# Grouped attention: float32 values with low halves from GpSimd, a folded maximum, and a new order of the steps

### What is the reference?

```python
q = (hidden_states @ Wq + bq).reshape(b, s, NH, HD).transpose(0, 2, 1, 3)
k = (encoder_hidden_states @ Wk + bk).reshape(b, se, NKV, HD).transpose(0, 2, 1, 3)
v = (encoder_hidden_states @ Wv + bv).reshape(b, se, NKV, HD).transpose(0, 2, 1, 3)
k = jnp.repeat(k, GROUPS, axis=1)
v = jnp.repeat(v, GROUPS, axis=1)
q = _rmsnorm(q, qn_w)
k = _rmsnorm(k, kn_w)
scale = 1.0 / np.sqrt(HD).astype(np.float32)
scores = jnp.einsum('bhsd,bhed->bhse', q, k) * scale
scores = scores + attention_mask[:, None, :, :]
probs = jax.nn.softmax(scores.astype(jnp.float32), axis=-1).astype(q.dtype)
out = jnp.einsum('bhse,bhed->bhsd', probs, v)
```

### What does the change do?

The values are copied from PSUM in float32 to `gc_vf`, two units deep; their high halves are read in place as a bfloat16 view of every second element, and GpSimd computes the low halves into `gc_vl`, which VectorE did before. VectorE folds the two halves of the running maximum into one tile of 224 columns, so TensorE makes two transposes of it where it made four, and the reduction reads half as much. The maximum is spread over the partitions by transposes of a broadcast operand in place of matmuls with the identity. The first group of values now stands before the maximum on TensorE, and the third group of squares before the last third of the weighted sum; VectorE takes its second and third group of keys and the variance earlier, GpSimd the inverse root. The branch `VIEWS = False`, which was not in use, is removed.

```diff
--- before.py
+++ after.py
@@ -1676,7 +1674,8 @@
         valid = env.sb(ctx, "gc_valid", [P, NTT], F32)
         kh = env.sb(ctx, "gc_kh", [P, 2, NP], BF16)
         kl = env.sb(ctx, "gc_kl", [P, 2, NP], BF16)
-        vb = env.sb(ctx, "gc_vb", [P, GKV, NTT, VW], BF16)
+        vf = env.sb(ctx, "gc_vf", [P, 2, NTT, GD + 2], F32)
+        vl = env.sb(ctx, "gc_vl", [P, 2, NTT, GD], BF16)
         s = env.sb(ctx, "gc_s", [P, 2, NTT, QN], F32)
         pl = env.sb(ctx, "gc_pl", [P, 2, NTT, QN], BF16)
         kvar = env.sb(ctx, "gc_kvar", [P, 2, NTT], F32)
@@ -1686,21 +1685,15 @@
         orow = env.sb(ctx, "gc_orow", [HQ, 2, GD], F32)
         sql = env.sb(ctx, "gc_sql", [P, NP], BF16)
         one16 = env.sb(ctx, "gc_one16", [P, 1], BF16)
-        if not VIEWS:
-            ph = env.sb(ctx, "gc_ph", [P, 2, NTT, QN], BF16)
-
         sq = env.x_chan[:, :, :].rearrange("p k n -> p (k n)")[:, 0:NP]
         m2 = env.z[:, 0:2, :].rearrange("p t d -> p (t d)")[:, 0:2 * QN]
-        if VIEWS:
-            sqh = sq.bitcast(BF16).rearrange("p (n w) -> p n w", w=2)[:, :, 1]
-        else:
-            sqh = env.z[:, 4:, :].rearrange("p t d -> p (t d)")[:, 0:NP // 2].bitcast(BF16)
+        sqh = sq.bitcast(BF16).rearrange("p (n w) -> p n w", w=2)[:, :, 1]
+        m1 = env.z[:, 2, :][:, 0:QN]
         w32 = s[:, 0, :, :].rearrange("p t q -> p (t q)")[:, 0:2 * KD * GKV * GD].rearrange("p (n k e) -> p n k e", n=2, k=KD)
 
+        vh = vf[:, :, :, :].bitcast(BF16).rearrange("p u t (d w) -> p u t d w", w=2)[:, :, :, :, 1]
+
         def high_of(h, lo, hi, a, b):
-
-            if not VIEWS:
-                return ph[:, h, lo:hi, a:b]
             return s[:, h, lo:hi, :].bitcast(BF16).rearrange("p t (q w) -> p t q w", w=2)[:, :, a:b, 1]
 
         sem = lambda n: env.sem(f"gc_{n}")
@@ -1714,8 +1707,9 @@
         v_ps, v_hi, v_ready = sem("v_ps"), sem("v_hi"), sem("v_ready")
         s_ps, s_used = sem("s_ps"), sem("s_used")
         run_first, run_own = sem("run_first"), sem("run_own")
+        m2_own = sem("m2_own")
         mx_ready, mt_ps, mt_ready, mb_ps = sem("mx_ready"), sem("mt_ps"), sem("mt_ready"), sem("mb_ps")
-        d_ready, e_ready, p_hi, p_ready = sem("d_ready"), sem("e_ready"), sem("p_hi"), sem("p_ready")
+        d_ready, e_ready, p_ready = sem("d_ready"), sem("e_ready"), sem("p_ready")
         pv_ps, ro_ready, o_ready = sem("pv_ps"), sem("ro_ready"), sem("o_ready")
         ot_ps, ot_ready = sem("ot_ps"), sem("ot_ready")
         block = ctx.enter_context(nc.Block())
@@ -1776,15 +1770,13 @@
             pool.memset(kh[:, :, NS:], 0.0)
             pool.memset(kl[:, :, NS:], 0.0)
             pool.memset(sq[:, NS:], 0.0)
-            if not VIEWS:
-                pool.memset(sqh[:, NS:], 0.0)
             pool.memset(sql[:, NS:], 0.0)
             pool.wait_ge(w_hi, 2)
             for n in range(2):
                 pool.tensor_tensor(wl[:, n, :, :], w32[:, n, :, :], wh[:, n, :, :], ALU.subtract).then_inc(w_ready, 1)
             pool.wait_ge(m_loaded, 32)
-            for k in range(GKV):
-                m = pool.tensor_tensor(vb[:, k, :, 128:130], bcast(valid[:, :], 2, 2), bcast(valid[:, :], 2, 2), ALU.mult)
+            for h in range(2):
+                m = pool.tensor_tensor(vf[:, h, :, GD:GD + 2], bcast(valid[:, :], 2, 2), bcast(valid[:, :], 2, 2), ALU.mult)
             m.then_inc(ones_ready, 1)
 
             def square_low(p, g):
@@ -1799,21 +1791,30 @@
 
             def low(unit, n):
                 lo, hi, h = n * CT, (n + 1) * CT, unit[1] % 2
-                pool.wait_ge(e_ready if VIEWS else p_hi, number(unit) * CH + n + 1)
+                pool.wait_ge(e_ready, number(unit) * CH + n + 1)
                 pool.tensor_tensor(pl[:, h, lo:hi, :], s[:, h, lo:hi, :], high_of(h, lo, hi, 0, QN),
                                    ALU.subtract).then_inc(p_ready, 1)
+
+            def value_low(p, g):
+                h, at = p[1] % 2, slice(g * GT, (g + 1) * GT)
+                pool.wait_ge(v_hi, (number(p) + 1) * NG + g + 1)
+                pool.tensor_tensor(vl[:, h, at, :], vf[:, h, at, 0:GD], vh[:, h, at, 0:GD], ALU.subtract).then_inc(v_ready, 1)
 
             def step(w, s_, p):
                 if p:
                     for g in range(NG):
                         square_low(p, g)
+                    value_low(p, 0)
+                    inverse(p)
                 if s_:
                     low(s_, 0)
+                    low(s_, 1)
                 if p:
-                    inverse(p)
+                    value_low(p, 1)
                 if s_:
-                    low(s_, 1)
                     low(s_, 2)
+                if p:
+                    value_low(p, 2)
 
             units(pool, step)
 
@@ -1826,7 +1827,7 @@
                 if k == 0 and g == 0:
                     pe.wait_ge(c_loaded[x], 16 * b + (16 if x else 32))
                 if g < 2:
-                    pe.wait_ge(v_ready, u * NG + g + 2)
+                    pe.wait_ge(v_hi, u * NG + g + 2)
                 else:
                     pe.wait_ge(k_ready, u * NG + 1)
                 for n, (c, (p1, p2)) in enumerate((c, ab) for c in range(KD) for ab in THREE):
@@ -1839,7 +1840,7 @@
                 if g < 2:
                     pe.wait_ge(k_ready, u * NG + g + 2)
                 else:
-                    pe.wait_ge(v_ready, u * NG + 4)
+                    pe.wait_ge(v_hi, u * NG + 4)
                 for t in tiles(g):
                     for n, (c, (p1, p2)) in enumerate((c, ab) for c in range(KD) for ab in THREE):
                         m = pe.matmul(ps[:, BANK[(g + 1) % 2], t % GT * GD:(t % GT + 1) * GD],
@@ -1871,15 +1872,16 @@
             def weigh(w, n):
                 k, u = w[1], number(w)
                 if n == 0:
-                    pe.wait_ge(v_ready, (u + 2) * NG)
+                    pe.wait_ge(v_ready, (u + 1) * NG)
                     pe.wait_ge(o_ready, u + 1)
                 pe.wait_ge(p_ready, u * CH + n + 1)
                 for t in range(n * CT, (n + 1) * CT):
                     for f in range(2):
                         at, to = f * HQ, (f + 1) * HQ
                         hi, lo = high_of(k % 2, t, t + 1, at, to)[:, 0, :], pl[:, k % 2, t, at:to]
-                        for i, (part, c, cols) in enumerate(((hi, 0, 129), (hi, 130, 128), (lo, 0, 129))):
-                            m = pe.matmul(ps[0:HQ, PV_BANK, f * 130:f * 130 + cols], part, vb[:, k, t, c:c + cols],
+                        values_hi, values_lo = vh[:, k % 2, t, 0:GD + 1], vl[:, k % 2, t, :]
+                        for i, (part, val) in enumerate(((hi, values_hi), (hi, values_lo), (lo, values_hi))):
+                            m = pe.matmul(ps[0:HQ, PV_BANK, f * 130:f * 130 + val.shape[-1]], part, val,
                                           start=(t == 0 and f == 0 and i == 0), stop=(t == NTT - 1), skip_group_check=True)
                 if n == CH - 1:
                     m.then_inc(pv_ps, 1)
@@ -1889,15 +1891,15 @@
                 pe.wait_ge(mx_ready, u + 2)
                 if not (isinstance(u, int) and u == 0):
                     pe.wait_ge(d_ready, u * CH)
-                for j in range(4):
-                    m = pe.transpose(ps[0:HQ, MAX_BANK, j * P:(j + 1) * P], m2[:, j * HQ:(j + 1) * HQ], env.ident[:, :])
+                for j in range(2):
+                    m = pe.transpose(ps[0:HQ, MAX_BANK, j * P:(j + 1) * P], m1[:, j * HQ:(j + 1) * HQ], env.ident[:, :])
                 m.then_inc(mt_ps, 1)
 
             def spread(unit):
                 pe.wait_ge(mt_ready, number(unit) + 1)
                 for f in range(2):
-                    m = pe.matmul(ps[:, MAX_BANK, f * HQ:(f + 1) * HQ], mt[:, f:f + 1].broadcast_to([HQ, P]),
-                                  env.ident[0:HQ, 0:HQ], start=True, stop=True)
+                    m = pe.transpose(ps[:, MAX_BANK, f * HQ:(f + 1) * HQ], mt[:, f:f + 1].broadcast_to([HQ, P]),
+                                     env.ident[0:HQ, 0:HQ])
                 m.then_inc(mb_ps, 1)
 
             def turn(w, p):
@@ -1933,22 +1935,22 @@
                     scores(s_, 5)
                 if p:
                     keys(p, 2)
+                    values(p, 0)
                 if s_:
                     maxima(s_)
                 if p:
-                    values(p, 0)
                     if w:
                         pe.wait_ge(ot_ready, number(w) + 1)
                     if s_:
                         pe.wait_ge(var_ready, number(p))
                     squares(p, 0)
                     squares(p, 1)
+                    squares(p, 2)
                 if s_:
                     spread(s_)
                 if w:
                     weigh(w, 2)
                 if p:
-                    squares(p, 2)
                     values(p, 1)
                     values(p, 2)
                 if w:
@@ -1961,6 +1963,7 @@
         @block.scalar
         def _(act):
             act.sem_inc(ot_ready, 1)
+            act.sem_inc(v_hi, NG)
```

(43 more changed lines are left out.)

### Where does the old version spend its time?

The page is one execution under the profiler, slowest core; times in us unless marked ns, Lnnn a source line. Parts: engine busy times, 40 slices in busy tenths (PEclk is TensorE's granted clock), DMA queues, the critical chain, the costliest instruction groups (busy, mean ns, idle before and its releaser), DMA issues. The chain is left out here.

```text
span 2596.7 us, 60962 instructions
## 1 busy us (share of the span) xinstructions
PE 2265.9 (87%) x24786; PEld 1731.6 (67%) x24786; DVE 1794.7 (69%) x3417; ACT 1187.5 (46%) x2108; POOL 1142.2 (44%) x951
## 2 busy tenths in 40 slices
PE   5988889998786969699898999999899899978997
PEld 4666677777443646477787777777777777755454
DVE  5898987777343558588787877878788788841434
ACT  5767767675112224354454454445445445420111
POOL 4333444331432223355455555545455445530563
PEclk9999999999897769899999999999999999988998
DMA  5535554552311000100000000000000000010441
GB/s 162 171 100 164 157 158 116 152 157 65 120 46 41 1 0 1 70 26 26 26 2 26 26 26 26 26 2 25 26 26 25 26 2 26 2 33 36 118 127 47
DMA packets 91223, 156.51 MB, mean 60 GB/s; under 512 B 14661, under 2 KB 70690, under 8 KB 90682
## 3 DMA queue, kind: packets, MB, share of 16 engines
q1 hardware_dynamic: 84794, 140.14, 17.6%
q0 software_dynamic: 6144, 12.30, 1.9%
HBM read 89.94 MB, written 25.58 MB: 44 GB/s over the span
## 5 line engine op out<-in xcount | busy, mean ns | idle before, releaser
L1803 POOL TENSOR_TENSOR gc_pl<-gc_s 128x896 bf16<-128x896 f32 x192 | 320.0, 1681 | 289.6 <-ACT gc_s L1992 289.6
L2061 DVE SCALAR_TENSOR_TENSOR gc_s<-ps,gc_rk,gc_mask 128x224 f32<-128x224 f32 x768 | 304.5, 444 | 122.3 <-PE ps L1867 105.1
L1792 POOL TENSOR_TENSOR gc_sql<-x_chan 128x512 bf16<-128x512 f32 (+1 forms) x192 | 196.1, 1021 | 298.6 <-ACT x_chan L1981 298.6
L1845 PE MATMUL ps<-gc_wh,gc_chl 128*128 128x128 bf16 x3072 | 285.8, 219 | 2.1 <-DVE gc_vb L2046 1.2
L1882 PE MATMUL ps<-gc_vb,gc_s 128*112 128x129 bf16 (+1 forms) x3072 | 283.9, 220 | 0.1
L1867 PE MATMUL ps<-qbuf,gc_kh 128*128 (+1 forms) x1536 | 247.7, 262 | 33.6 <-issue 21.9
L1981 ACT ACTIVATE x_chan<-ps,cols 128x512 f32<-128x512 f32 (+1 forms) x192 | 129.1, 672 | 322.4 <-PE ps L1833 322.4
L1882 PEld LDWEIGHTS ps<-gc_vb,gc_s 128*112 128x112 bf16 x3072 | 274.5, 130 | 0.5 <-POOL gc_pl L1803 0.2
L1882 PE MATMUL ps<-gc_vb,gc_pl 128*112 128x129 bf16 x1536 | 271.9, 219 | 0.0
L1845 PE MATMUL ps<-gc_wl,gc_chl 128*128 128x128 bf16 x1536 | 267.0, 219 | 0.0
L408 POOL TENSOR_TENSOR ll_cl<-ll_c,ll_ch 128x1000 bf16<-128x1000 f32 x48 | 107.6, 2241 | 352.6 <-ACT ll_ch L660 352.6
(11 more groups left out here) (250 smaller groups left out, 5783.8 us busy)
## 6 DMA issues: line engine op xcount, KB each, us to landing
ll_c<-in_ctx_t SPq DMA_DIRECT2D x48, 500.0 KB, 6.5
ll_kk<-ll_kh SPq DMA_DIRECT2D x384, 62.5 KB, 2.3
gc_chl<-ctx_split SPq DMA_DIRECT2D x32, 750.0 KB, 5.6
ll_kk<-ll_kl POOLq DMA_DIRECT2D x192, 62.5 KB, 2.3
ctx_split<-ll_ch SPq DMA_DIRECT2D x48, 250.0 KB, 6.1
ctx_split<-ll_cl SPq DMA_DIRECT2D x48, 250.0 KB, 6.2
e_wtb<-e_rows SPq DMA_DIRECT2D x24, 448.0 KB, 5.0
e_w<-in_w1b SPq DMA_DIRECT2D x8, 736.0 KB, 4.3
```

Of the source, the lines that this page charges most:

```text
L1792: pool.tensor_tensor(sql[:, group(g)], sq[:, group(g)], sqh[:, group(g)], ALU.subtract).then_inc(sq_ready, 1)
L1803: pool.tensor_tensor(pl[:, h, lo:hi, :], s[:, h, lo:hi, :], high_of(h, lo, hi, 0, QN), ALU.subtract).then_inc(p_ready, 1)
L1845: m = pe.matmul(ps[:, BANK[(g + 1) % 2], t % GT * GD:(t % GT + 1) * GD], chl[:, x, p1, c, t * P:(t + 1) * P], (wh, wl)[p2][:, 1, c, k * GD ...
L2061: m = v.scalar_tensor_tensor(s[:, k % 2, t, :].rearrange("p (a q) -> p a q", q=S), ps[:, SC_BANK[j % 2], o:o + QN].rearrange("p (a q) -> p ...
```

### How long did it take before?

| What | us |
|---|---|
| median of three runs | 2598.25 |
| the profiled execution, its own time | 2598.46 |
| its span in the trace | 2596.7 |
| TensorE matmuls busy, whole kernel | 2265.9 (87%) |
| VectorE busy | 1794.7 (69%) |
| ScalarE busy | 1187.5 (46%) |
| GpSimd busy | 1142.2 (44%) |
| busy from 1350 to 1750 us: TensorE, VectorE, ScalarE, GpSimd | 367.08, 312.16, 190.71, 207.25 |
| granted TensorE clock from 1350 to 1750 us | 0.99 of full |

### Did it help?

New time over old: 0.9732, so faster.

The kernel after takes 2526.38 us (median of four runs, 2523.64 to 2530.43) against 2597.7 us for the kernel before in the same set of runs: a ratio of 0.9732, 95% interval 0.9716 to 0.9748, or 71 us less. The forecast was 2484 us with a range of 2450 to 2525. The direction was right, but only 62% of the forecast gain came, and the time lies just outside the range.

A forecast was written before the change was run, and what follows sets the result against it. TensorE was taken to set the pace of the 64-unit loop. At most 2.0 + 0.3 + 0.35 = 2.7 us a unit (170 us) was cut to 1.8 us, 64 x 1.8 = 115 us, giving 2484 us, range 2450 to 2525.

The forecast's parts named there:

- these waits: TensorE's waits on VectorE, 1350 to 1750 us: folded maximum 24.3 us, score banks 11.4 us, low halves of keys 5.2 us.
- VectorE's chain after the last scores: VectorE: scaling, two or three maxima and new fold, some 2.4 us plus some keys, against 2.6 us of TensorE work.
- Slower by a strided operand: Weighted-sum matmuls: four-byte stride at half rate costs 48 x 0.055 = 2.6 us a unit, giving 2620 us; slower 0.05.
- the experts' matmuls with such a view: Experts already stream a strided view at 366 ns against 357 ns packed, so slowing by stride was given little.
- load waits of 2.0 us a unit: TensorE in the unit loop: three waits on VectorE, 40.9 us in the stretch, counted as 2.0 us a unit of gain.
- its 2.7 us to 1.8: Unit loop: at most 2.0 + 0.3 + 0.35 = 2.7 us gain a unit, of which 1.8 us was kept.
- the gaps between loop turns: Gaps between turns of the unit loop: claimed to stay; no size given.
- The transposes were sized well: TensorE: two of four maximum transposes go, about 0.3 us; the spread halves from 0.68 to 0.35 us a unit.
- 0.3 us of waiting ahead of the spread: TensorE: VectorE's third keys stand before the reduction, so the spread may wait 0.3 us.
- GpSimd kept up: GpSimd: three more passes near 1.02 us make 13.3 us of a 17 to 18 us unit, so it holds.

### Why the gain was there, and why it was smaller than forecast

**The main cause of the gain: TensorE waits less for VectorE.** TensorE sets the pace of the loop. In the kernel before, its weight loads waited 79.7 us in all for the running maximum, 39.7 us for score banks and 16.2 us for low halves of keys. After the change the last two are at 0.7 and 1.7 us, and the first at 58.9 us: 74 us less load wait in a kernel that became 71 us faster (2597.7 to 2526.4 us). The forecast named these waits. They are not the whole account, for a wait of the loads is not all lost, and the two sets of transposes save up to 0.5 us a unit beside them. Split by runs: the new order alone (first values ahead of the transposes of the maximum, second keys earlier on VectorE) in the kernel before gave 44 us, to 2554.6 us. Values with their low halves on GpSimd, the spread by transposes and the rest of the new order gave about 49 us more, to 2506.0 us with no fold; no run splits these. The fold of the maximum gave 20 us back.

**The step that failed: the forecast priced VectorE's chain after the last scores, with the new fold of 224 elements in it, at 2.4 us, and let 2.6 us of keys and values on TensorE cover it.** It counted the scaling and two or three maxima beside the fold. Two scalings of 0.44 us and two maxima of 0.62 us are 2.1 of these 2.4 us, which leaves at most 0.3 us for the fold. Free of GpSimd it takes 0.39 us, but in the change it took 1.13 us in 56 of 64 units, and TensorE's loads waited for it 0.89 us in a typical unit, where the forecast had close to nothing. The cause is that it is the one operation of VectorE in this loop that reads two full operands from SBUF, and in 62 of 64 units it started 0.09 to 0.17 us after GpSimd had begun a pass of 0.98 us that also reads SBUF; it ended 0.24 us after that pass. With the same fold and GpSimd made to start after it, all 64 folds took 0.39 us, the wait for the fold fell from 58.9 to 5.5 us in all, and the kernel took 2506.3 us; the squares that GpSimd then delivered later made TensorE wait 23.0 us. With the fold rewritten so that no operation reads two operands from SBUF, the kernel took 2490.8 us, 36 us less than the change and inside the forecast range. So this step is 36 of the 42 us between forecast and time. The rest of the sum came within 7 us, in part because misses in it cancelled, as the next points tell.

The Trainium skill states this rule on its page "SBUF — State Buffer", section "Who interferes with whom": a VectorE instruction with two SBUF inputs contends with a GpSimd instruction that reads SBUF, and the second to start waits until the first is done. The traces here agree: 1.13 us behind a GpSimd pass, 0.39 us ahead of one, and 0.39 us for a maximum with one operand in PSUM in the middle of one. The other direction they hardly test: the one GpSimd pass that began while a fold ran had 0.12 us of overlap and took its usual 1.04 us.

**Slower by a strided operand: the halved rate did not come, as forecast.** The high halves of the values are read with a stride of four bytes. The forecast feared 0.055 us more for each of 48 matmuls, 2.6 us a unit, and gave it little chance. The 24 matmuls of a third of the weighted sum take 1.44 us from first load to the next part's first load, where with packed values they took 1.40 us, 0.058 us each. That is some 0.04 us three times a unit, about 7 us in all. The mean time of one matmul with values as the moving operand and the packed low halves of the exponentials as the other is 220 ns after the change; before it was 218 ns, from 1350 to 1750 us:

```profile
L1882 PE MATMUL ps<-gc_vb,gc_pl 128*112 128x129 bf16 x492 | 86.8, 218 | 0.0
```

No run changes the stride alone, so that the stride is the reason is likely and not shown. The forecast had no term for these 7 us; it took the difference between the experts' matmuls with such a view and with a packed operand (366 against 357 ns) for nothing.

**The waits were counted at full length, and not all of a wait is lost.** The forecast added load waits of 2.0 us a unit. The matmuls themselves waited less, from 1350 to 1750 us in the kernel before:

```profile
PE ps L1893 <- DVE z L2079: 18.9, 21, 1.0
...
PE ps L1867 <- DVE gc_s L2061: 2.8, 14, 0.2
```

That is 18.9 us for the maximum where the loads waited 24.3 us, and 2.8 us for score banks where the loads waited 11.4 us: while a load waited, matmuls ahead of it were still running. The loads behind a wait catch up as well. The two score tiles after the wait for their bank took 0.50 us of loads where without the wait they take 0.70 us, and the first values took 1.30 us behind a wait in the kernel before and 1.53 us without one in the change. The forecast cut its 2.7 us to 1.8 for other reasons (keys ahead of the fold, a wait before the spread, the gaps between loop turns). That this was near what the kernel with the rewritten fold gained (105.6 us against the kernel before it ran beside, 1.65 us a unit) is in part luck.

**The transposes were sized well.** Copying the maximum for each query to all partitions, the spread, went from 0.68 to 0.41 us a unit of busy time with two passes in place of four (0.35 forecast). The transposes of the folded maximum went from 0.65 to 0.43 us with two in place of four, 0.22 us less where the forecast had 0.3 us. The forecast of 0.3 us of waiting ahead of the spread in each unit was wrong in the change (0.8 us in the whole kernel); there all three groups of squares stand before the spread on TensorE, while VectorE does its keys and the reduction. It showed in the kernel with no fold, where the reduction is longer (24.6 us in all).

**GpSimd kept up, as forecast.** Its three new passes a unit for the low halves of the values, 1.04 us each, do not appear among TensorE's waits from 1350 to 1750 us; GpSimd's load there went from 207 to 286 of 400 us. It cost time all the same, by what it did to the fold.

### What carries over to other kernels?

Before an operation is added to VectorE, look where its two operands lie and what GpSimd does at that moment: here an operation with both in SBUF lasted until GpSimd's pass had ended, and one operand in PSUM freed it. Where an engine that sets the pace waits for a chain on another, put independent work of its own in front of the wait, and check what the next link of the chain (here the reduction) then costs. Where a wait of TensorE grows, look at its clock behind the wait too: here that made a loss of 80 us into one of 130 us. A new operation on that chain is worth a price of its own, from a row with the same kinds of operands, not of the same size.

### What did the runs show of the hardware?

- A maximum of 224 float32 elements took 0.39 us on VectorE alone and 1.13 us when it started 0.09 us after a GpSimd pass of 0.98 us, with both operands in SBUF. With one operand in PSUM it took 0.39 us beside the same pass.
- With transposes in place of float32 matmuls with the identity, two passes a unit did for the same two blocks what four did before, 0.41 us busy against 0.68 us.
- In the kernel with the first values behind the transposes of the maximum, TensorE's loads waited 2.5 us in nearly every unit. In 36 of 57 units the granted clock fell behind that wait (to 0.75 and 0.60 over the stretches shown), and such a unit took 20.3 to 20.5 us in place of 19.0 us. After the waits of 0.9 us of the change and of 1.35 us in the kernel before, the granted clock of the stretches behind them was 1.00.
- With the moving operand read as every second bfloat16 element, the matmuls of the weighted sum whose other operand is a packed low half took 220 ns in the mean, and 218 ns in the kernel before with both packed.
